# Square roots of a transformer layer moved from ScalarE's tables to integer and multiply instructions of VectorE

## The diff under test

The square root and the reciprocal in `ln_tile` and `emit_mid_A` are replaced by a reciprocal square root made of ten VectorE instructions: a shift and a subtraction on the bits as integers, and two Newton steps of four instructions. The gate's Sigmoid becomes a Tanh and a scale and shift on VectorE. The Silu table is loaded at the start.

```diff
+        sch.op("scalar", lambda s: s.preload_act_table(AF.Silu), writes=["acttab"])
+        def emit_rsqrt(dst_f, dst_i, src_f, src_i, tmp_f, kdst, ksrc, ktmp):
+            sch.op("vector", lambda v: v.tensor_scalar(
+                dst_i, src_i, 1, None, ALU.logical_shift_right),
+                reads=[ksrc], writes=[kdst])
+            sch.op("vector", lambda v: v.tensor_scalar(
+                dst_i, dst_i, -1, RSQ_MAGIC, ALU.mult, ALU.add),
+                reads=[kdst], writes=[kdst])
+            for _ in range(2):
+                sch.op("vector", lambda v: v.tensor_mul(tmp_f, dst_f, dst_f),
+                       reads=[kdst], writes=[ktmp])
+                sch.op("vector", lambda v: v.tensor_mul(tmp_f, tmp_f, src_f),
+                       reads=[ktmp, ksrc], writes=[ktmp])
+                sch.op("vector", lambda v: v.tensor_scalar(
+                    tmp_f, tmp_f, -0.5, 1.5, ALU.mult, ALU.add),
+                    reads=[ktmp], writes=[ktmp])
+                sch.op("vector", lambda v: v.tensor_mul(dst_f, dst_f, tmp_f),
+                       reads=[kdst, ktmp], writes=[kdst])
...
-            sch.op("scalar", lambda s: s.activation(lns[:, 5:6], lns[:, 4:5], AF.Sqrt),
-                   reads=["lns4"], writes=["lns5"])
-            sch.op("vector", lambda v: v.reciprocal(lns[:, 6:7], lns[:, 5:6]),
-                   reads=["lns5"], writes=["lns6"])
+            emit_rsqrt(lns[:, 6:7], lnsi[:, 6:7], lns[:, 4:5], lnsi[:, 4:5],
+                       lns[:, 5:6], "lns6", "lns4", "lns5")
...
-            for (n2_, inv_, nk, ik) in ((n2q_, invq_, nqk, iqk), (n2k_, invk_, nkk, ikk)):
-                sch.op("scalar", lambda s, n2_=n2_, inv_=inv_: s.activation(
-                    inv_, n2_, AF.Sqrt), reads=[nk], writes=[ik + "s"])
-                sch.op("vector", lambda v, inv_=inv_: v.reciprocal(inv_, inv_),
-                       reads=[ik + "s"], writes=[ik])
+            emit_rsqrt(invq_, invqi, n2q_, n2qi, rsq[:, 0:8], iqk, nqk, "rsqA")
+            emit_rsqrt(invk_, invki, n2k_, n2ki, rsq[:, 8:16], ikk, nkk, "rsqB")
...
-            sch.op("scalar", lambda s, pg=pg, gs=gs: s.activation(gs, pg, AF.Sigmoid),
-                   reads=["pg"], writes=[f"gsc{t}"])
+            sch.op("scalar", lambda s, pg=pg, gs=gs: s.activation(
+                gs, pg, AF.Tanh, scale=cpi[:, 5:6]),
+                reads=["pg", "cpi"], writes=[f"gsc{t}"])
+            sch.op("vector", lambda v, gs=gs: v.tensor_scalar(
+                gs, gs, 0.5, 0.5, ALU.mult, ALU.add),
+                reads=[f"gsc{t}"], writes=[f"gsc{t}"])
```

More of the change, by code:

```diff
@@ L311, in _build @@
         cpi = st.enter_context(nc.sbuf_tensor("cpi", [128, 6], F32))
+        rsq = st.enter_context(nc.sbuf_tensor("rsq", [128, 16], F32))
         pb0 = st.enter_context(nc.psum_tensor("pb0", [128, 2048], F32))
@@ L475, in _build @@
             return nc
+        RSQ_MAGIC = 0x5F3759DF
+        def emit_rsqrt(dst_f, dst_i, src_f, src_i, tmp_f, kdst, ksrc, ktmp):
[15 more added lines that the diff above has]
+                       reads=[kdst, ktmp], writes=[kdst])
         def ln_tile(src_ap, src_keys, lnxs_ap, lnxs_w):
@@ L492, in ln_tile @@
                    reads=["lns4"], writes=["lns4"])
-            sch.op("scalar", lambda s: s.activation(lns[:, 5:6], lns[:, 4:5], AF.Sqrt),
-                   reads=["lns4"], writes=["lns5"])
-            sch.op("vector", lambda v: v.reciprocal(lns[:, 6:7], lns[:, 5:6]),
-                   reads=["lns5"], writes=["lns6"])
+            lnsi = lns[:].bitcast(I32)
+            emit_rsqrt(lns[:, 6:7], lnsi[:, 6:7], lns[:, 4:5], lnsi[:, 4:5],
+                       lns[:, 5:6], "lns6", "lns4", "lns5")
             sch.op("vector", lambda v: v.scalar_tensor_tensor(
@@ L638, in emit_mid_A @@
                 reads=["sqk"], writes=[nkk])
-            for (n2_, inv_, nk, ik) in ((n2q_, invq_, nqk, iqk), (n2k_, invk_, nkk, ikk)):
-                sch.op("scalar", lambda s, n2_=n2_, inv_=inv_: s.activation(
-                    inv_, n2_, AF.Sqrt), reads=[nk], writes=[ik + "s"])
-                sch.op("vector", lambda v, inv_=inv_: v.reciprocal(inv_, inv_),
-                       reads=[ik + "s"], writes=[ik])
+            n2qi = n2q[:].bitcast(I32)[:, par * 8:par * 8 + 8]
+            n2ki = n2k[:].bitcast(I32)[:, par * 8:par * 8 + 8]
+            invqi = invq[:].bitcast(I32)[:, par * 8:par * 8 + 8]
+            invki = invk[:].bitcast(I32)[:, par * 8:par * 8 + 8]
+            emit_rsqrt(invq_, invqi, n2q_, n2qi, rsq[:, 0:8], iqk, nqk, "rsqA")
+            emit_rsqrt(invk_, invki, n2k_, n2ki, rsq[:, 8:16], ikk, nkk, "rsqB")
             for h in range(8):
```

## The computation

```python
mod = silu(c) @ wmod                       # sa, ca, ga, sb, cb, gb
h = layernorm(x) * (1 + ca) + sa           # (x - mean) / sqrt(var + 1e-5)
q, k, v = h @ Wq.T + bq, h @ Wk.T + bk, h @ Wv.T + bv
q, k = rope(q), rope(k)
# per head: x / max(sqrt(sum(x*x)), 1e-6), then p = x @ R.T, [sin(p), cos(p)]
qp, kp = feats(q), feats(k)
kv  = einsum('bhsf,bhsd->bsfd', kp, v)     # sum over heads
out = einsum('bhsf,bsfd->bhsd', qp, kv)
x = x + ga * (out @ Wo.T + bo)
h = layernorm(x) * (1 + cb) + sb
scores = sigmoid(h @ gate_w.T)             # 8 experts, top 2
x = x + gb * (routed_experts(h, scores) + shared_expert(h))
```

## Baseline

| | |
|---|---|
| time, median of 3 runs (lowest, highest) | 3875.01 us (3871.69, 4066.3) |
| the profiled execution's own time | 3877.0 us |
| its span, slowest core (all 8 cores) | 3875.5 us (3834.8 to 3875.5) |
| busy: PE / DVE / ACT | 2523.5 / 1313.9 / 417.5 us |
| chain that ended last: PE, DMA, DVE, issue, ACT | 50%, 25%, 13%, 7%, 3% |

### Profiler output for the unedited kernel

One profiled execution on the slowest core, in us unless ns is written; L12 is line 12 of the kernel. 1 busy time (PEld: TensorE's weight loads), 2 busy tenths in 40 slices (PEclk: granted clock), 3 DMA queues, 4 the chain that ended last, 5 costly groups with the idle time before them and its releaser, 6 DMA issues.

```text
span 3875.5 us, 31784 instructions; the slowest of 8 cores (3834.8 to 3875.5 us)
## 1 busy us (share of the span) xinstructions
PE 2523.5 (65%) x10824; PEld 1086.4 (28%) x10824; DVE 1313.9 (34%) x2272; ACT 417.5 (11%) x445; POOL 169.8 (4%) x294
## 2 busy tenths in 40 slices
PE   3359722228943232593399579986899589976886
PEld 1124311113411111131144234432344234432332
DVE  0466266555433334436422022221222122211203
ACT  0121222231121212002100000000000000000000
POOL 0000000010000101000000000000000000000000
PEclk8569855558966565695599789997999889988998
DMA  9513100022343444520243864448543854457547
GB/s 166 113 44 66 35 17 25 27 45 46 60 75 63 73 76 108 115 44 0 45 87 66 175 220 109 92 87 233 163 93 66 191 213 101 93 112 228 163 77 267
DMA packets 84936, 395.06 MB, mean 102 GB/s; under 512 B 7184, under 2 KB 7440, under 8 KB 75312
## 3 DMA queue, kind: packets, MB, share of 16 engines
q0 software_dynamic: 41536, 208.26, 31.0%
q1 hardware_dynamic: 33696, 146.98, 10.8%
q10 hardware_dynamic: 9552, 37.80, 2.7%
HBM read 538.26 MB, written 46.20 MB: 151 GB/s over the span
## 4 chain that ended last, share of the span: by engine, by line
PE 50%; DMA 25%; DVE 13%; issue 7%; ACT 3%; DVEq 0%; POOL 0%; ACTq 0%; POOLq 0%; SPq 0%
PE pb L971 23%; PE pb L573 9%; PE pb L1047 8%; DMA AW<-wmod 7%; DMA AW<-w2scr 5%; DMA AW<-w2i 4%; DMA w2scr<-AW 4%; PE pb L845 3%; DMA AW<-w1i 2%; DVE AMS L740 2%; PE pb L421 2%; PE pb L539 2%; DVE AHT L544 1%; DVE AMS L1059 1%; PE pb L509 1%
## 5 line engine op out<-in xcount | busy, mean ns | idle before, releaser
L971 PE MATMUL pb<-AHT,AW 128*128 128x512 bf16 x4608 | 1008.5, 381 | 59.2 <-DMA AW<-w1i 40.9
L1047 PE MATMUL pb<-AW,AOT 128*128 128x512 bf16 x2304 | 596.9, 426 | 282.5 <-DMA AW<-w2i 151.1
L971 PEld LDWEIGHTS pb<-AHT,AW 128*128 128x128 bf16 x4608 | 451.1, 98 | 616.6 <-issue 85.6
L1047 PEld LDWEIGHTS pb<-AW,AOT 128*128 128x128 bf16 x2304 | 242.9, 107 | 636.5 <-issue 429.5
L573 PE MATMUL pb<-AW,AHT 128*128 128x512 bf16 x1536 | 352.4, 383 | 0.0
L1059 DVE TENSOR_TENSOR AMS<-pb,AMS 128x2048 f32<-128x2048 f32 x40 | 91.7, 2292 | 723.2 <-PE pb L1047 721.1
L421 PE MATMUL pb<-AW,scol 128*1 128x512 bf16 x384 | 137.4, 536 | 214.3 <-DMA AW<-wmod 207.6
L539 PE MATMUL pb<-identf,AX 128*128 128x128 f32 x256 | 98.8, 444 | 260.0 <-ACT AX L500 221.0
L995 ACT ACTIVATE AMS<-AMS 128x1024 f32<-128x1024 f32 x64 | 67.7, 1057 | 1437.5 <-DVE AMS L992 1437.5
L997 DVE TENSOR_TENSOR AMS<-pb,AMS 128x1024 f32<-128x1024 f32 x64 | 78.4, 1225 | 374.7 <-PE pb L971 374.7
L573 PEld LDWEIGHTS pb<-AW,AHT 128*128 128x128 bf16 x1536 | 143.4, 98 | 183.4 <-issue 27.1
(11 more groups left out here) (132 smaller groups left out, 1639.3 us busy)
## 6 DMA issues: line engine op xcount, KB each, us to landing
AW<-w2scr SPq DMA_DIRECT2D x54, 2048.0 KB, 9.2
AW<-wmod POOLq DMA_DIRECT2D x24, 2048.0 KB, 18.5
w2scr<-AW ACTq DMA_DIRECT2D x18, 2048.0 KB
AW<-w1i POOLq DMA_DIRECT2D x32, 1024.0 KB, 8.1
AW<-w3i POOLq DMA_DIRECT2D x32, 1024.0 KB, 8.6
AW<-w2i POOLq DMA_DIRECT2D x16, 2048.0 KB, 23.1
AX<-xin SPq DMA_DIRECT2D x16, 1024.0 KB, 5.9
AW<-wqt POOLq DMA_DIRECT2D x4, 2048.0 KB, 18.7
```

The source lines that it names most:

```text
L971: ins = tt.matmul(pu[:, th * 512:(th + 1) * 512], slot(sl)[:, ic * 128:(ic + 1) * 128], ahtb[:, ic * 1024 + th * 512: ic * 1024 + (th + 1) ...
L1047: ins = tt.matmul(pw[:, ob * 512:(ob + 1) * 512], hebuf[:, hc * 1024 + tau * 128: hc * 1024 + tau * 128 + 128], slot(ws)[:, ob * 512:(ob + ...
```

## A guess before measuring

The change acts where TensorE doesn't bound: layernorms, mid loops and gate, chains of small steps between engines. Layernorm tiles 39 + mid tiles 78 - Sin loads 10 + gate 1 = +108 us, trimmed to +102: 3977 us, range 3945 to 3995.

## On the chip

Run time went up by 2.5%.

The changed kernel takes 3973.4 us (median of 10 runs; the kernel before, beside it, 3883.9). In some runs of either kernel the cores of one die or of both show a lower clock and take some per cent longer, and the ratios here leave those runs out. The ratio is 1.0251, with a 95% interval of 1.0227 to 1.0276: 2.5% slower, +97 us on 3875. The forecast was +102 us, 3977.

The account below looks back on a forecast made before the run.

Parts of the forecast that it names:

- 1 for the gate: Gate: eight VectorE steps of 0.27 us, less a table load, cost +1 us.
- 6 taken off the sum: Whole kernel: +108 us lowered to +102, since several steps are 0.26 us and some ends elsewhere can move.
- A layernorm tile pays 2.15 us, or 0.9 where a table load goes: Layernorm tiles: ten steps cost 2.7 us; 14 tiles without a load pay +2.15, 10 with one +0.9.
- The layernorm stages: Both layernorms: their tiles are part of the 24 layernorm tiles that together cost +39 us.
- A mid tile pays 4.9 us, in all 16: Both mid loops: twenty steps take 5.4 us where 0.51 passed, +4.9 us per tile, +78 us for 16.
- The table loads are worth 10 us for Sin, and 1.28 for each of the Sqrt loads of layernorm tiles: Sin loads are on the chain in the first mid loop only, -10 us; 10 of 24 layernorm tiles lose a load.
- The second mid loop pays in full, since the wmod transfers are issued behind the mid part: Second mid loop: each 28 us wmod transfer is issued behind the mid part, not beside it, so all counts.
- the rival: Second mid loop hides its 39 us behind the wmod transfers, giving 3938 us; chance of within 2% overall 0.16.

## Looking back

### Why the prediction was right, and where it was not

The forecast was 3977 us, 2.6% slower; the kernel takes 3973.4 us and is 2.5% slower. The main cause is the one forecast: each root on VectorE is a chain of ten tiny instructions of which each starts 0.26 to 0.27 us after the one before, and that chain lies on the way from tile to tile. With the second Newton step left out, four instructions less per root, the kernel was 38 us faster (ratio to the kernel before 1.0080 for 1.0179). But the total was near partly by luck: with its waits in the order of the kernel before, the changed kernel is 69 us slower (ratio 1.0179), where 102 were forecast, and an effect outside the forecast, the order of waits, added 28. By stage, the forecast had 32 us for the two layernorm stages, 36 for the first mid loop, 39 for the second and 1 for the gate, less 6 taken off the sum; measured were 43, 29, 21 and 2, and the experts were 3 shorter. The layernorm stages came out 11 us over and the two loops 25 under, and these partly cancelled.

**A layernorm tile pays 2.15 us, or 0.9 where a table load goes: right.** From the first sum to the normalizing instruction a tile without a load took 6.24 us before and 8.35 us after, +2.11. The first tile of the first layernorm stage, which had a load, took 7.53 and 8.37, +0.84; that of the second paid less, 7.89 and 8.36.

**The layernorm stages: the term was too small, since an effect was missing.** Eight tiles, seven at 2.15 us and one at 0.9, were to cost 16 us; they cost 21.4 and 21.5. The rest is the 16 TensorE transposes at the end of each tile: the stretch with them takes 12.01 us for 11.25. They wait for two semaphores in the opposite order, because the scheduler sorts waits by the memory address of the semaphore's Python object. Each wait is an instruction on TensorE's side, and with the late semaphore first a second wait instruction, 0.10 us, follows before the transpose can start. With nothing but the old order of the waits put back, the changed kernel's ratio fell from 1.0251 to 1.0179, 28 us (15 to 41); with nothing but the new order put into the kernel before, that became 0.77% slower, 30 us (19 to 41). So something over a quarter of the 97 us is not in the arithmetic that was changed at all. The transposes by themselves make 18 us of it (24 tiles of 0.76). The profile of the kernel before could not show it; only the line `sorted(deps)` could have warned of it.

**A mid tile pays 4.9 us, in all 16: right for 14 of them.** The stretch from the norm's sum to the first scaling grew by 4.6 us, from 0.51 to 5.08, a little less than counted, as the steps average 0.25. The first tile of each loop did not pay but gained. The step that failed is counting all sixteen alike from one tile in the middle. Waits of the second mid loop's first tile before (line waited for: us in total, times, longest):

```profile
DVE invq L642 <- ACT invk L640: 55.5, 1, 55.5
```

and after:

```profile
DVE AMS L688 <- PE pb L682: 47.3, 2, 47.1
```

The square root stood in ScalarE's queue behind the copies of the v projection, and VectorE waited 55.5 us for it. On VectorE the root is done long before the projection ends; what VectorE then waits for is TensorE. The first tile's period fell from 95.3 to 91.0 us in the first loop and from 86.4 to 83.4 on four cores and 80.8 on the others in the second. That is 9 us off the sum in each loop. Counting it, the first loop with the projection ahead of it grew by 29.3 us where 36 were forecast, although its transposes took 6 us more (eight tiles of 0.75).

**The table loads are worth 10 us for Sin, and 1.28 for each of the Sqrt loads of layernorm tiles: right.** With Square in place of Sqrt in the kernel before, which leaves the root out, needs no change of tables and adds no step, the kernel took 0.51% less, 20 us (7 to 32). Each load that went from a layernorm tile gave its own 1.28 us back and no more. Of the 36 loads, 46 us of ScalarE's time, about half were on the chain; the 15 of the second mid loop were hidden, as that loop took 567.4 us without them and 568.1 with them.

**The second mid loop pays in full, since the wmod transfers are issued behind the mid part: half wrong.** It grew by 20.7 us, where 39 were forecast. The first tile explains 9. In each of the next six tiles the last of the small transfers, behind which the wmod transfers are issued, is issued 33.9 us after the tile's first instruction where it was 29.2, on every core alike. So the added 4.7 us arrive there in full, the order that was read from the chain is right, and the rival, that these transfers hide all 39 us, is not. But from there to the next tile it takes 34.8 us for 36.1 as the mean of the cores, which gives back 1.3 us per tile, and that is the other 9 or so, with the 0.2 us by which each tile's step was overcounted. What gives it back is open: with the waits in their old order, on another chip, the changed kernel took 36.0 us there and gave nothing back. With one Newton step less the loop saved 12.9 of the 15 us that the steps add up to, so most of a step passes through.

**The clock** is no cause: the mean granted clock fell from 0.794 to 0.788, but in the experts' stage, where TensorE is busy, it stayed (0.91 and 0.92), and that stage took 1930 us for 1933. The projections, where TensorE is busy too, took as long as before, within 0.6 us.

### What to carry to other kernels

Moving a function off ScalarE to save its table loads trades 1.28 us per load that is on the chain for the whole length of the dependent chain that replaces it, which in this kernel was 0.26 us per step even on one column; count the steps, and count only the loads that nothing hides. Count the first tile of a loop by itself, since an in-order queue may hold it up behind other work. And give a scheduler's waits an order that the source decides, with the wait that comes last placed by choice: sorted by object address, a change of nothing but their order moved this kernel by 0.7 to 0.8%, which no reading of the edited lines can find.

### What the runs showed of the hardware that I had not expected

The order of two waits on the same instruction matters when the second is already met. With VectorE's semaphore waited for last, the transpose starts 0.14 us after VectorE's end; with it waited for first, and TensorE's own (long met) after it, 0.24 us. In between, the trace has one wait instruction of 51 ns in the first case and two, 0.10 us apart, in the second. That is 0.10 us per dependency and 0.75 us per 16 transposes, of which seven dependencies lie on the chain. All waits of the kernel together make 28 to 30 us by the ratios, with intervals from 15 to 41 us, in both directions of the test.

The VectorE step of 0.26 us hardly depends on width or type: an integer shift of 128x1 lasts 154 ns, an fp32 product of 128x8 167 ns, and the starts are 0.26 and 0.27 us apart. In the same way a table load costs its own 1283 ns and no more: with two of them gone from a tile, 2.56 us went.
